# A third PSUM bank for the transposed scores of two batches, and another order of ScalarE's copies around the first scores

### What does this kernel compute?

```python
def _L0_xattn_ref(target, source, target_mask, source_mask, Wq, bq, Wk, bk, Wv, bv):
    # target, source: [16, 128, 256]; 16 heads of 8 rows
    q = einsum('oc,bct->bot', Wq, target) + bq[None, :, None]
    k = einsum('oc,bcs->bos', Wk, source) + bk[None, :, None]
    v = einsum('oc,bcs->bos', Wv, source) + bv[None, :, None]
    dot = einsum('bhdt,bhds->bhts', q, k) / sqrt(8)      # 16 heads, 256 x 256 each
    mask = target_mask[:, :, :, None] * source_mask[:, :, None, :]
    dot = mask * dot - (1.0 - mask) * 1e6
    amap = softmax(dot, axis=-1) * mask
    return einsum('bhts,bhds->bhdt', amap, v)            # joined to [16, 128, 256]
```

### What was edited?

The transposed scores of batches 0 and 1 (slots 10 to 25) rotate over banks 4, 5 and 7, and TensorE's wait in front of each head is one exponential shorter. From batch 2 on they use banks 4 and 5 as before. In ScalarE's program `q_placed(1)` moves from slot -5 to slot -8, directly behind `k_middle(1)` and ahead of the casts of batch 1's q; the k chain of batch 2 moves from slots 0 to 2 to slots 2 and 3 on ScalarE, GpSimd and the DMA queue, so that in each of these slots the `q_placed` of batch 0 stands ahead of it.

```diff
-def k_step(slot, offset, first):
-    return 1 if slot == first else (None if due(slot, offset) == 1 else due(slot, offset))
+def k_step(slot, offset, first, second):
+    if slot in (first, second):
+        return 1 if slot == first else 2
+    n = due(slot, offset)
+    return None if n in (1, 2) else n
...
+        def turned_bank(i, s):
+            return bank[(4, 5, 7)[(2 * i + s) % 3]] if i < 2 * SLOTS else bank[4 + s]
...
-                n = k_step(t, -14, -8)
+                n = k_step(t, -14, -8, 3)
...
                             if kt == 0:
-                                at_least(pe, sem("prob2_ready"), 16 * n + 2 * k + s - 1)
-                            last = mm(bank[4 + s][:, kt * E:(kt + 1) * E], ks[r][rows, k, kt * P:(kt + 1) * P],
+                                at_least(pe, sem("prob2_ready"), 16 * n + 2 * k + s - (2 if n < 2 else 1))
+                            last = mm(turned_bank(SLOTS * n + k, s)[:, kt * E:(kt + 1) * E], ks[r][rows, k, kt * P:(kt + 1) * P],
                                       qs[r][rows, k, :], start=True, stop=True)
...
-                        nc.scalar.activation(prob2[quad][:, k % 4, s, :], bank[4 + s][:], ACT.Exp
+                        nc.scalar.activation(prob2[quad][:, k % 4, s, :], turned_bank(SLOTS * n + k, s)[:], ACT.Exp
...
                 if t == -8:
                     q_placed(0)
-                if t == -5:
-                    q_placed(1)
                 if 1 <= t < SLOTS - 1:
                     q_placed(t + 1)
                 if t == -8:
                     k_middle(1)
+                    q_placed(1)
...
-                n = k_step(t, -16, -9)
+                n = k_step(t, -16, -9, 2)
...
-                n = due(t, -15)
-                if n is not None and n != 1:
+                n = 2 if t == 3 else due(t, -15)
+                if n == 0 or n == 2 and t == 3 or n and n > 2:
                     k_middle(n)
...
-                n = k_step(t, -15, -9)
+                n = k_step(t, -15, -9, 2)
...
-                n = k_step(t, -14, -8)
+                n = k_step(t, -14, -8, 3)
```

### What does the profiler show before the change?

How to read it: one execution, slowest core, us unless ns; L and a number is a source line. 1 busy time by engine, 2 the same in 40 slices (tenths; PEclk the granted TensorE clock), 3 DMA queues, 4 the chain that set the end, 5 groups by cost and what they waited for, 6 DMA issues and landing times.

```text
span 519.8 us, 12990 instructions
## 1 busy us (share of the span) xinstructions
PE 480.0 (92%) x4809; PEld 334.1 (64%) x4809; DVE 395.1 (76%) x713; ACT 350.9 (68%) x1058; POOL 199.6 (38%) x264
## 2 busy tenths in 40 slices
PE   5899999999877787799999999999999999999897
PEld 3788888888644333376566675666665766655676
DVE  5799999998844946778878878888788788776352
ACT  1889898998926556666766766667677666556531
POOL 3678686632015412514424335235144243112110
PEclk9999999999999958899999999999999999999999
DMA  5716412110314656556466575475664563420200
GB/s 161 236 42 145 92 30 42 22 34 19 76 38 120 179 127 180 131 148 170 119 158 145 140 183 136 137 188 124 146 172 123 151 179 95 114 75 22 82 11 21
DMA packets 67172, 58.65 MB, mean 113 GB/s; under 512 B 8037, under 2 KB 61605, under 8 KB 67109
## 3 DMA queue, kind: packets, MB, share of 16 engines
q1 hardware_dynamic: 66372, 55.71, 41.4%
q0 software_dynamic: 736, 2.10, 1.8%
HBM read 31.17 MB, written 24.25 MB: 107 GB/s over the span
## 4 chain that ended last, share of the span: by engine, by line
PE 63%; DMA 15%; DVE 6%; ACT 5%; issue 4%; SPq 4%; POOL 2%; DVEq 0%; ACTq 0%
PE bank L583 10%; PE bank L552 8%; PE bank L596 7%; DMA o_dram<-ints 7%; PE score L499 5%; DMA small<-o_dram 4%; PE bank L464 4%; PE score L616 4%; PE bank L641 4%; PE bank L479 3%; PE score L510 3%; PE score L523 3%; PE score L446 2%; ACT wide L885 2%; PE score L583 1%
## 5 line engine op out<-in xcount | busy, mean ns | idle before, releaser
L885 ACT ACTIVATE wide<-bank 128x512 f32<-128x512 f32 x256 | 139.2, 596 | 53.3 <-PE bank L641 52.2
L1169 DVE TENSOR_REDUCE nmax<-score 128x4 f32<-128x1024 f32 x128 | 154.4, 1216 | 17.2 <-PE score L616 16.6
L552 PE MATMUL bank<-wide,va 128*16 128x256 f32 x1024 | 69.1, 402 | 4.3 <-DVE small L1186 1.2
L641 PE MATMUL bank<-qs,turned 56*128 56x256 bf16 x512 | 53.4, 277 | 6.0 <-ACT wide L885 4.0
L616 PE MATMUL score<-turned,qs 56*128 56x256 bf16 x512 | 51.2, 278 | 4.9 <-ACT qs L842 4.1
L583 PE MATMUL bank<-small,w_gate 128*128 128x128 f32 x352 | 50.4, 286 | 4.6 <-DVE mid L1109 3.0
L583 PEld LDWEIGHTS bank<-small,w_gate 128*128 128x128 f32 x352 | 42.6, 191 | 15.2 <-DVE mid L1109 6.2
L596 PE MATMUL bank<-w_down,mid 128*128 128x256 f32 x168 | 46.4, 398 | 3.1 <-DVE mid L1109 3.1
L583 PE MATMUL bank<-small,w_up 128*128 128x128 f32 x352 | 47.9, 279 | 0.0
L552 PEld LDWEIGHTS bank<-wide,va 128*16 128x16 f32 x1024 | 26.9, 99 | 32.3 <-issue 16.5
L1106 DVE SCALAR_TENSOR_TENSOR small<-small,bank 128x256 f32<-128x256 f32 x44 | 18.2, 413 | 38.8 <-ACT small L854 38.8
(11 more groups left out here) (159 smaller groups left out, 960.5 us busy)
## 6 DMA issues: line engine op xcount, KB each, us to landing
o_dram<-ints SPq DMA_DIRECT2D x15, 512.0 KB, 5.5
turned<-k_dram SPq DMA_DIRECT2D x32, 224.0 KB
qs<-q_dram SPq DMA_DIRECT2D x30, 224.0 KB
k_dram<-small SPq DMA_DIRECT2D x16, 384.0 KB, 3.7
q_dram<-small SPq DMA_DIRECT2D x15, 384.0 KB, 3.4
small<-o_dram SPq DMA_DIRECT2D x30, 128.0 KB, 2.7
wide<-in_x SPq DMA_DIRECT2D x16, 128.0 KB
x_all<-small SPq DMA_DIRECT2D x16, 128.0 KB
```

The costliest lines, as they stand in the source:

```text
L552: last = mm(bank[6][32 * g:32 * g + 2 * DH2, s * E:(s + 1) * E], va[n % RING][:, kt, 8 * s + 4 * quad + g, :], prob2[quad][:, g, s, kt * E ...
L641: last = mm(bank[4 + s][:, kt * E:(kt + 1) * E], ks[r][rows, k, kt * P:(kt + 1) * P], qs[r][rows, k, :], start=True, stop=True)
L885: nc.scalar.activation(prob2[quad][:, k % 4, s, :], bank[4 + s][:], ACT.Exp).then_inc(sem("prob2_ready"), 1)
L1169: v.tensor_reduce(nmax2[r].rearrange("p (s k a) -> p k s a", s=2, k=SLOTS)[:, k], score[k % 2].rearrange("p s (a t) -> p s a t", a=2), AX_ ...
```

### What were the times without the change?

| | before |
|---|---|
| median of 3 runs | 519.6 us (517.48 to 522.32) |
| profiled execution, its own time | 521.79 us |
| span of its trace | 519.8 us |
| PE (TensorE) busy | 480.0 us, 92% |
| DVE (VectorE) busy | 395.1 us, 76% |
| ACT (ScalarE) busy | 350.9 us, 68% |
| POOL (GpSimd) busy | 199.6 us, 38% |

### Faster or slower?

The edit saved 0.65% of the run time.

| | before | after |
|---|---|---|
| median, 20 runs each, side by side | 521.72 us (517.14 to 524.76) | 517.65 us (513.94 to 519.62) |
| ratio, 95% interval | | 0.9935 (0.9916 to 0.9954) |
| profiled execution, span of its trace | 519.8 us | 514.3 us |
| PE busy | 480.0 us | 476.2 us |
| mean granted clock of that trace | 0.980 | 0.987 |

A forecast was written before the change was run, and what follows sets the result against it. Bound by latencies between engines up to about 220 us, then by TensorE; 4.0 us of bank waits less 1.4 us and a few tenths gives about 2.3 us, so 519.6 - 2.3 = 517.3 us, range 514.2 to 520.3.

The forecast's parts named there:

- the sum: Whole kernel: waits for the bank saved, less hidden ones and a few tenths, about 2.3 us, giving 517.3 us.
- the clock as a far risk: Slots 1 to 7 done sooner, TensorE idle longer before slot 8, low clock costs about 5 us: 522.3 us, slower.
- the denser stretch keeping the clock up: Behind 179 us: the same clock mechanism could also help if denser work keeps the clock up; no size given.
- 4.0 us of waits for ScalarE: TensorE's 12 waits for the bank ScalarE reads, taken away by the third bank; less 1.4 us leaves 2.6 us.
- the waits in slots 23 and 25: Two waits per slot, about 0.7 us together, gain nothing, as ScalarE or a transfer ends later anyway; 1.4 us subtracted.
- The new order: ScalarE's reordering: batch 1's first scores in slot 8 still wait for transfers until 175.93 us; gain 0 to 0.2 us.
- near 179.5 us: Start of the transposed scores, unchanged because the transpose of batch 0's maxima stands behind slot 8's scores in TensorE's program.
- slots 1 to 7 would run some 2 us sooner: ScalarE's reordering lets the scores of slots 1 to 7 run some 2 us sooner, ahead of slot 8's wait.

### Why the prediction came out near the time and where it was wrong

The prediction said 517.3 us, 2.3 us less than before; measured were 517.65 us, and by the ratio of 0.9935 (0.9916 to 0.9954) a gain of 3.4 us. In a later comparison the same kernel gave 0.9964 (0.9937 to 0.9992), 1.9 us. The size is right, its make-up is not. That 517.65 us lies so near is luck in part: beside the changed kernel the kernel before took 521.72 us and not 519.6 us, so the starting point was 2.1 us too low and the gain too small. And the gain itself reached its size by the clock, which the sum did not hold.

**The main cause.** Most of the gain, by estimate 1.75 of 2.30 us, came over TensorE's granted clock. In the kernel before, TensorE waited in slots 10 to 25 again and again for some tenths of a microsecond until ScalarE had read a bank, and ran the middle of that stretch at a mean clock of 0.71; the same 138 matmuls were busy for 16.60 us there and for 11.10 us in the changed kernel, at 1.00. (The transposed scores of two batches fill slots 10 to 25, eight slots to a batch; the first product with v stands in slot 13, batch 1's in slot 21, the feed-forward block begins in slot 26.) Two measurements carry this.

First, dummy products were put into the gaps instead of the third bank, so that no real instruction waits less. In the kernel before, with its gaps filled, the ratio was 0.9977 (0.9951 to 1.0004); with more of them filled 0.9984 (0.9954 to 1.0013), although the mean clock rose to 0.988. Neither is clear by itself, but their mean spans lay 1.0 and 1.2 us below that of the kernel before on the same chip, 24 executions against 57, with a standard error of 0.45 us for the mean of the two. With the new order of ScalarE's copies and filled gaps the kernel took 517.48 us, ratio 0.9959 (0.9929 to 0.9988), while the new order by itself gave 0.9989 (0.9958 to 1.0020) on another chip.

Second, over 86 traced executions of the kernel before, on three chips, and 32 of the changed one, a span falls by 2.84 us for each 0.01 of mean granted clock (least squares with one level for each kernel, standard error 0.23). The changed kernel has 0.9848 where the one before has 0.9787, which is 1.75 us of the 2.30 us between their mean spans; about 0.5 us, standard error 0.3, is left for all else. This is a correlation: which executions draw a low clock is not under control. The share differs between comparisons on one chip: 1.5 of 1.8 us for the whole change, and 1.3 of 2.3 us with the third bank alone. With dummy products ahead of slot 8 in both kernels their mean spans lay 3.7 us apart, 2.1 us of it by their clocks.

That the clock brings time with no real work starting sooner is shown by the filled gaps taken together; that it carries most of the gain is an estimate from the spread of the runs.

**The step that failed: the clock as a far risk.** The prediction took the clock only as a way to a loss, by scores done sooner and a longer idle time ahead of slot 8, and named the denser stretch keeping the clock up in half a sentence, with no size. Both happened. The clock did fall earlier, to 0.66 between 175 and 180 us, where it had been 1.00 before. But in the trace of the changed kernel it was back at 1.00 by 180 us and stayed so until 205 us; in that of the new order without the third bank it was 0.50 from 180 to 188 us. The stretches, in this order: before, after, after, the new order alone (window, length, busy time and count of PE, PEld, DVE, ACT and POOL, granted clock, DMA share, GB/s):

```profile
175.00:180.00 5.00, 3.47 (x29) 1.73 (x29) 4.29 (x6) 1.86 (x5) 2.00 (x3) 1.00 0.69 201
...
175.00:180.00 5.00, 4.15 (x26) 2.37 (x27) 3.75 (x6) 1.70 (x3) 1.21 (x3) 0.66 0.64 192
180.00:205.00 25.00, 17.96 (x219) 8.71 (x215) 17.26 (x20) 19.86 (x38) 8.60 (x12) 1.00 0.68 177
...
180.00:188.00 8.00, 6.21 (x36) 2.69 (x36) 5.65 (x7) 4.56 (x10) 3.05 (x4) 0.50 0.77 195
```

The rows to size it were at hand: 16 matmuls of `attended` (the product with v) at 1.91 us at the low clock and 1.06 us at the full one, with 64 such matmuls between 187 and 203 us of the kernel before.

The Trainium skill, page "TensorE: Matmul & The Clock Gate", section "A second HAM failure mode: psum-queue depth-cycling", tells of a kernel that cycles through PSUM banks and idles so briefly and so often between groups of matmuls that its clock swings between the two levels. This case agrees: the matmuls' waits for a bank that ScalarE was reading were 0.5 us at most, and with the longer ones filled the mean clock was 0.9865 instead of 0.9793 under the new order and 0.9827 instead of 0.9788 under the old one.

**The wait itself was mis-sized.** The prediction took 4.0 us of waits for ScalarE away whole, less 1.4 us for two slots. Measured, 2.1 us of them stay in the changed kernel: the second head of a pair now waits for the exponential that the first head waited for before, that of the first head one pair earlier. What they are worth on the path can be read where the clock was 1.00 on both sides: from slot 10 to slot 13 the kernel before with filled gaps took 6.30 us and the changed one 5.33 us, from slot 13 to slot 21 15.59 us against 14.87 us. The dummy products are not what makes the difference: without them, the changed kernel with TensorE waiting for as many exponentials as before took 15.58 us from slot 13 to slot 21, at 1.00 too. So 1.7 us are won by slot 21, where the prediction had about 2.3 us in all.

**Given back later.** The prediction said that the waits in slots 23 and 25 are hidden behind ScalarE or the placed maxima; it did not see what would come last once the slots were quicker. The transpose in slot 24 now waits 2.4 us for VectorE, which waits for batch 0's output on its way to DRAM and back (5.07 us and 2.42 us of transfers); slots 21 to 26 took 15.96 us, and 14.91 us in the kernel before with filled gaps, at a clock of 0.70 and 0.79. This gives about 1 us back, part of it by the clock, and leaves about 0.7 us, an estimate from single traces that fits the 0.5 us above. That this trip is the limit was read from the trace; no run took it away.

**What held.** The new order was put at 0 to 0.2 us: its ratio by itself, 0.9989 (0.9958 to 1.0020), agrees, though it does not shut out 2 us. The transposed scores began at 179.70 us where "near 179.5 us" was forecast, since the scores of slot 8 ahead of them wait for the load of batch 1's q. That slots 1 to 7 would run some 2 us sooner held up to slot 4 (slot 2 at 165.37 instead of 167.45 us), and only 0.5 us of it was left from slot 5 on (slot 7 at 174.03 instead of 174.52 us), as slot 4 came to wait 0.93 us for the load of the context.

### What carries over to other kernels?

Where TensorE alternates with another engine in steps of about a microsecond, price a removed wait twice: by what it brings on the path at the full clock, and by what the stretch costs at the granted clock that its gaps lead to. Read the granted clock of the stretch first, and if it is low, put dummy products into the gaps as an experiment: it tells the two apart, as far as the dummy products cost nothing themselves. Take several executions for it: one trace here overstated the change. And when a stretch becomes quicker, look for the transfer round trip that was hidden behind it; here that trip and a low clock beside it took back about 1 us of the 1.7 us that the shorter waits had won.

### What did the runs show of the hardware?

- The granted clock fell although no wait of TensorE just ahead was long: in the trace of the kernel before it fell shortly after 181 us, and from 176 us to there the longest wait that the timeline names is 0.69 us. One execution alone does not tell what a gap does: with the third bank but the old number to wait for, gaps unfilled, the clock from slot 13 to slot 21 was 1.00 too, in the execution that was profiled. For that the means over 10 and more executions were needed.
- The mean granted clock differs from one execution of one program to the next (0.970 to 0.990 over 29 executions of the kernel before on one chip), and the times go with it (correlation -0.79 over 86 executions). A single pair of traces, 519.8 and 514.3 us, overstated the change: the mean spans lie 2.3 us apart, and the ratio gives 3.4 us.
- A higher mean clock that came with dummy products did not bring its whole price: with the most of them it rose from 0.9787 to 0.9879, for which 2.84 us for each 0.01 would give 2.6 us, and the mean span fell by 1.2 us.
